# Gate, prototype distances, weights and normalisation with other steps, and new slot tables, in an eight-core network kernel

**Profile.** One profiled execution on the slowest core, in us unless ns is written; L12 is line 12 of the kernel. 1 busy time (PEld: TensorE's weight loads), 2 busy tenths in 40 slices (PEclk: granted clock), 3 DMA queues, 4 the chain that ended last, 5 costly groups with the idle time before them and its releaser, 6 DMA issues. The chain is left out here.

```text
span 503.5 us, 11235 instructions; the slowest of 8 cores (497.7 to 503.5 us)
## 1 busy us (share of the span) xinstructions
PE 402.5 (80%) x3611; PEld 278.8 (55%) x3611; DVE 240.6 (48%) x685; ACT 250.3 (50%) x864; POOL 146.4 (29%) x172
## 2 busy tenths in 40 slices
PE   1997458888997986888878189759989988989666
PEld 0864246557785765545656134336654566766545
DVE  2205556557546455857673635546243223441251
ACT  1233536687966575667642033564366467663101
POOL 4202103555525253347440010332030012130010
PEclk9979766999999897989799669987999999999877
DMA  6640012212034535020000000000000000000000
GB/s 159 136 123 1 0 29 57 58 28 70 18 85 100 154 128 125 22 64 3 1 2 0 1 0 1 2 2 1 2 1 2 2 3 2 3 2 2 21 0 23
DMA packets 20521, 18.02 MB, mean 36 GB/s; under 512 B 7536, under 2 KB 15536, under 8 KB 20208
## 3 DMA queue, kind: packets, MB, share of 16 engines
q1 hardware_dynamic: 17584, 13.10, 10.7%
q10 hardware_dynamic: 2880, 4.19, 2.7%
HBM read 7.32 MB, written 2.62 MB: 20 GB/s over the span
## 5 line engine op out<-in xcount | busy, mean ns | idle before, releaser
L1425 POOL TENSOR_TENSOR latent_p<-latent_p,latent_rinv 128x1024 f32<-128x1024 f32 (+1 forms) x48 | 76.8, 1616 | 90.5 <-DVE latent_rinv L1294 90.5
L1369 ACT ACTIVATE latent_p<-bank,latent_nmax 128x128 f32<-128x128 f32 (+3 forms) x128 | 67.5, 540 | 30.4 <-DVE latent_nmax L1289 30.0
L1289 DVE TENSOR_REDUCE latent_nmax<-bank 128x1 f32<-128x384 f32 (+3 forms) x88 | 55.0, 635 | 34.6 <-PE bank L1501 34.4
L1499 PE MATMUL bank<-latent_stack,q_stack 128*128 128x128 f32 (+3 forms) x128 | 53.3, 468 | 10.0 <-DVE lat L1273 6.2
L1511 PE MATMUL bank<-ident,latent_p 128*128 128x128 f32 x320 | 48.6, 295 | 11.0 <-POOL latent_p L1425 7.2
L1873 ACT ACTIVATE local_p<-bank,local_nmax 128x65 f32<-128x65 f32 x128 | 38.6, 315 | 30.2 <-DVE local_nmax L1779 26.6
L1511 PEld LDWEIGHTS bank<-ident,latent_p 128*128 128x128 f32 x320 | 38.0, 152 | 15.9 <-issue 15.7
L1377 ACT COPY latent_pT<-bank 128x512 f32<-128x512 f32 x56 | 32.4, 599 | 22.7 <-PE bank L1511 22.5
L1735 POOL TENSOR_TENSOR local_p<-local_p,local_rinv 128x256 f32<-128x256 f32 x32 | 19.8, 618 | 79.5 <-DVE local_rinv L1784 79.5
L372 PE MATMUL bank<-expert_w,moe_xnT 128*128 128x512 f32 x64 | 36.2, 668 | 5.2 <-ACT moe_part L329 3.9
L1499 PEld LDWEIGHTS bank<-latent_stack,q_stack 128*128 128x128 f32 x128 | 27.0, 213 | 17.4 <-issue 16.4
(11 more groups left out here) (236 smaller groups left out, 737.8 us busy)
## 6 DMA issues: line engine op xcount, KB each, us to landing
q_stack<-q_high SPq DMA_DIRECT2D x56, 64.0 KB, 2.1
q_stack<-q_low SPq DMA_DIRECT2D x56, 64.0 KB, 2.0
wqkv<-in_L_attn_w_qkv SPq DMA_DIRECT2D x3, 512.0 KB
products_per_g<-fold_buf ACTq DMA_DIRECT2D x1, 1024.0 KB, 6.1
T<-products_per_g ACTq DMA_DIRECT2D x1, 1024.0 KB, 6.1
products_per_h<-fold_buf ACTq DMA_DIRECT2D x1, 1024.0 KB, 5.1
x_res<-in_L_attn_x_bld SPq DMA_DIRECT2D x2, 256.0 KB, 4.0
expert_w<-in_L_ffn_expert_w SPq DMA_DIRECT2D x1, 512.0 KB, 9.3
```

Source lines behind the costliest of these rows:

```text
L1289: nc.vector.tensor_reduce(self.nmax[:, u % 2, j0:j1], self.scored(u, beat), AX.X, ALU.max, negate=True).then_inc(self.mx.sem, 1)
L1369: nc.scalar.activation(self.p[:, u % self.PBUFS, j, 0:n], self.scored(u, beat)[:, j - j0, :], ACT.Exp, bias=self.nmax[:, u % 2, j:j + 1], ...
L1425: nc.gpsimd.tensor_tensor(pu, pu, bc(self.rinv[:, u % 4, :], 2, end - start), ALU.mult).then_inc(self.normed.sem, 1)
L1499: nc.tensor.matmul(bank[:, j - j0, :], self.qS[:, (b * NG + g) % 2, j, qb * P:(qb + 1) * P], self.latS[:, b, 0:(qb + 1) * P], start=True, ...
```

**Old kernel.**

| what | value |
|---|---|
| time, median of 3 runs | 504.91 us (504.82 to 505.23) |
| profiled execution: its time, and the span of its slowest core | 505.18 us, 503.5 us |
| spans of the 8 cores | 497.7 to 503.5 us |
| granted TensorE clock, mean of a core | 0.905 to 0.920 |
| busy share PE, DVE, ACT, POOL | 80%, 48%, 50%, 29% |
| 15 to 70 us (start: mixture 0, weights) | PE busy 41.55 of 55 us, granted clock 0.81 |
| 250 to 300 us (between the attentions) | PE busy 32.26 of 50 us, granted clock 0.79 |
| 345 to 400 us (local attention) | PE busy 51.60 of 55 us, granted clock 0.99 |
| 400 to 460 us (local attention) | PE busy 53.22 of 60 us, granted clock 1.00 |
| 480 to 503.5 us (last prototype stage) | PE busy 15.36 of 23.5 us, granted clock 0.79 |

**Task.**

```python
x = x + 0.5 * mixture(layernorm(x));  x = x + latent_attention(layernorm(x))
x = x + 0.5 * mixture(layernorm(x));  x = x + 0.5 * prototypes(layernorm(x))
x = x + local_attention(layernorm(x)); x = x + 0.5 * prototypes(layernorm(x))

def layernorm(x): return (x - mean(x)) / sqrt(var(x) + 1e-5)

def mixture(x):                                 # 8 experts
    g = softmax(x @ gate_w + gate_b)
    w = g * (g >= 0.1)
    w = w / where(sum(w) == 0, 1, sum(w))
    return sum over e of w[:, e] * (x @ expert_w[e] + expert_b[e])

def prototypes(x):                              # 32 prototypes, rank 16
    dists = sqrt(maximum(x2 + p2 - 2 * (x @ prototypes.T), 0))
    w = softmax(-dists / t);  topw, topi = top_k(w, 2);  topw = topw / sum(topw)
    return sum of the two: topw * (A[topi] @ (B[topi] @ x) + bias[topi])
```

**Patch.** The normalisation adds epsilon (as 128 times epsilon) in one of the VectorE sums, and GpSimd's separate addition goes. The mixture's gate adds its bias on TensorE (a matmul of the identity with the bias opens the bank), takes the negated maximum on VectorE, and ScalarE does four exponentials with that maximum as bias and the sums as by-products; the threshold is compared with 0.1 times the sum instead of after a division, and the test for a zero sum goes. The prototype stage adds half the prototypes' squares on TensorE in the same way; ScalarE then forms the distances by four `Relu` activations in place of three VectorE operations. GpSimd's power over 8 columns becomes two over 4, each issued when its minimum is there. The weights take five VectorE operations in place of seven. All slot tables and the numbers of `keep_warm` matmuls are set anew, in the two attentions and the weight preparation too.

```diff
@@ Norm
-        nc.vector.tensor_tensor(self.sums[:, 2, :], self.st[:, :, 2], self.st[:, :, 5], ALU.add).then_inc(self.sums_done.sem, 1)
+        nc.vector.scalar_tensor_tensor(self.sums[:, 2, :], self.st[:, :, 2], EPS * D, self.st[:, :, 5],
+                                       ALU.add, ALU.add).then_inc(self.sums_done.sem, 1)
...
-        nc.gpsimd.tensor_tensor(self.var_eps[:, :], self.var[:, :], m.eps[:, :], ALU.add).then_inc(self.ve_done.sem, 1)
-        pool.wait_ge(self.ve_done.sem, self.ve_done.at(u))
         nc.gpsimd.tensor_tensor(self.rstd[:, :], self.var_eps[:, :], m.neg_half[:, :], ALU.pow).then_inc(self.rstd_done.sem, 1)
@@ Moe
-    TICKS = 69
-    WARM = (0, 4, 3, 0)
-    LOW_AT, HIGH_AT, LOW_OUT, HIGH_OUT, PAIR_AT, ADD_AT = (30, 44, 54, 60), (37, 43, 52, 59), (36, 44, 56, 63), (37, 44, 55, 59), (36, 51, 58, 63), (49, 63, 66, 66)
+    TICKS = 65
+    WARM = (0, 4, 2, 0)
+    LOW_AT, HIGH_AT, LOW_OUT, HIGH_OUT, PAIR_AT, ADD_AT = (26, 42, 50, 56), (30, 39, 45, 54), (28, 44, 52, 57), (34, 41, 46, 55), (42, 44, 55, 57), (54, 56, 61, 61)
@@ Moe.vector (the ticks 18 to 31 before are 18 and 22 to 27 after)
-                nc.vector.tensor_tensor(lg[:, :, :], m.side[1][:, 0:NT * NE].rearrange("p (k e) -> p k e", e=NE),
-                                        bc(m.gate_b[:, :], 1, NT), ALU.add).then_inc(gate.sem, 1)
+                nc.vector.tensor_reduce(small[:, 0, :], m.side[1][:, 0:NT * NE].rearrange("p (k e) -> p k e", e=NE),
+                                        AX.X, ALU.max, negate=True).then_inc(self.centred.sem, 1)
-                nc.vector.tensor_reduce(small[:, 0, :], lg[:, :, :], AX.X, ALU.max).then_inc(gate.sem, 1)
-                nc.vector.tensor_tensor(lg[:, :, :], lg[:, :, :], bc(small[:, 0, :], 2, NE), ALU.subtract).then_inc(self.centred.sem, 1)
-                nc.vector.tensor_reduce(small[:, 1, :], ex[:, :, :], AX.X, ALU.add).then_inc(gate.sem, 1)
-                nc.vector.reciprocal(small[:, 2, :], small[:, 1, :]).then_inc(gate.sem, 1)
-                nc.vector.tensor_tensor(ex[:, :, :], ex[:, :, :], bc(small[:, 2, :], 2, NE), ALU.mult).then_inc(gate.sem, 1)
-                nc.vector.scalar_tensor_tensor(lg[:, :, :], ex[:, :, :], GATE_MIN, ex[:, :, :],
-                                               ALU.is_ge, ALU.mult).then_inc(gate.sem, 1)
+                nc.vector.tensor_scalar(small[:, 2, :], small[:, 1, :], GATE_MIN, None, ALU.mult).then_inc(gate.sem, 1)
+                nc.vector.tensor_tensor(lg[:, :, :], ex[:, :, :], bc(small[:, 2, :], 2, NE), ALU.is_ge).then_inc(gate.sem, 1)
+                nc.vector.tensor_tensor(lg[:, :, :], lg[:, :, :], ex[:, :, :], ALU.mult).then_inc(gate.sem, 1)
                 nc.vector.tensor_reduce(small[:, 3, :], lg[:, :, :], AX.X, ALU.add).then_inc(gate.sem, 1)
-                nc.vector.scalar_tensor_tensor(small[:, 4, :], small[:, 3, :], 0.0, small[:, 3, :],
-                                               ALU.is_equal, ALU.add).then_inc(gate.sem, 1)
-                nc.vector.reciprocal(small[:, 5, :], small[:, 4, :]).then_inc(gate.sem, 1)
+                nc.vector.reciprocal(small[:, 5, :], small[:, 3, :]).then_inc(gate.sem, 1)
@@ Moe.scalar
-            elif t == 22:
+            elif t == 20:
-                nc.scalar.activation(self.ex[:, :, :], self.lg[:, :, :], ACT.Exp).then_inc(self.e_done.sem, 1)
+                for k in range(NT):
+                    last = nc.scalar.activation(self.ex[:, k, :], m.side[1][:, k * NE:(k + 1) * NE], ACT.Exp,
+                                                bias=self.small[:, 0, k:k + 1], accum_out=self.small[:, 1, k:k + 1])
+                last.then_inc(self.e_done.sem, 1)
@@ Moe.tensor
+                nc.tensor.matmul(m.side[1][:, 0:NT * NE].rearrange("p (k e) -> p k e", e=NE), m.ident[:, :], bc(m.gate_b[:, :], 1, NT),
+                                 start=True, stop=False, skip_group_check=True)
                 for k in range(NT):
                     last = nc.tensor.matmul(m.side[1][:, k * NE:(k + 1) * NE], self.xnT[:, k * P:(k + 1) * P],
-                                            m.gate_w[:, :], start=True, stop=True)
+                                            m.gate_w[:, :], start=False, stop=(k == NT - 1), skip_group_check=True)
@@ Proto
-    TICKS = 68
+    TICKS = 64
-    WARM, WARM_NORM = 6, 9
-    WEIGH_AT, DOWN_AT, TURN_AT, BACK_AT, UP_AT = (46, 51, 53, 54), (26, 50, 54, 60), (54, 57, 63, 64), (51, 56, 61, 62), (63, 65, 65, 65)
+    WARM, WARM_NORM = 14, 10
+    WEIGH_AT, DOWN_AT, TURN_AT, BACK_AT, UP_AT = (43, 46, 49, 61), (26, 46, 51, 58), (49, 55, 59, 59), (52, 54, 58, 63), (59, 61, 62, 62)
@@ Proto.vector
-                nc.vector.scalar_tensor_tensor(d2[:, :, :], m.side[1][:, 0:P].rearrange("p (k n) -> p k n", n=NPROTO),
-                                               -2.0, bc(m.proto_sq[:, :], 1, NT), ALU.mult, ALU.add).then_inc(near.sem, 1)
-                nc.vector.tensor_tensor(d2[:, :, :], d2[:, :, :], bc(self.x2[:, :], 2, NPROTO), ALU.add).then_inc(near.sem, 1)
-                nc.vector.tensor_scalar(d2[:, :, :], d2[:, :, :], 0.0, None, ALU.max).then_inc(near.sem, 1)
...
-                nc.vector.tensor_scalar(small[:, 6, :], small[:, 5, :], 1.0, None, ALU.add).then_inc(top.sem, 1)
+                nc.vector.tensor_scalar(small[:, 6, :], small[:, 5, :], 2.0, 2.0, ALU.mult, ALU.add).then_inc(top.sem, 1)
+                nc.vector.tensor_tensor(second[:, :, :], second[:, :, :], bc(small[:, 5, :], 2, NPROTO), ALU.mult).then_inc(top.sem, 1)
                 nc.vector.reciprocal(small[:, 7, :], small[:, 6, :]).then_inc(top.sem, 1)
-                nc.vector.tensor_scalar(small[:, 8, :], small[:, 7, :], 0.5, None, ALU.mult).then_inc(top.sem, 1)
-                nc.vector.scalar_tensor_tensor(small[:, 9, :], small[:, 5, :], 0.5, small[:, 7, :], ALU.mult, ALU.mult).then_inc(top.sem, 1)
-                nc.vector.tensor_tensor(first[:, :, :], first[:, :, :], bc(small[:, 8, :], 2, NPROTO), ALU.mult).then_inc(top.sem, 1)
-                nc.vector.tensor_tensor(second[:, :, :], second[:, :, :], bc(small[:, 9, :], 2, NPROTO), ALU.mult).then_inc(top.sem, 1)
-                nc.vector.tensor_tensor(self.w[:, :, :], first[:, :, :], second[:, :, :], ALU.add).then_inc(self.w_done.sem, 1)
+                nc.vector.tensor_tensor(first[:, :, :], first[:, :, :], second[:, :, :], ALU.add).then_inc(top.sem, 1)
+                nc.vector.tensor_tensor(self.w[:, :, :], first[:, :, :], bc(small[:, 7, :], 2, NPROTO), ALU.mult).then_inc(self.w_done.sem, 1)
@@ Proto.scalar
+                for k in range(NT):
+                    last = nc.scalar.activation(self.d2[:, k, :], m.side[1][:, k * NPROTO:(k + 1) * NPROTO], ACT.Relu,
+                                                bias=self.x2[:, k:k + 1], scale=-2.0)
+                last.then_inc(self.near.sem, 1)
@@ Proto.pool
-            elif t == 33:
-                pool.wait_ge(self.pair_done.sem, self.pair_done.at(use))
-                nc.gpsimd.tensor_tensor(self.dist[:, :, :], self.small[:, 0:3:2, :], m.half[:, :, :], ALU.pow).then_inc(self.dist_done.sem, 1)
+            elif t == 22:
+                pool.wait_ge(self.top.sem, self.top.at(use, 1))
+                nc.gpsimd.tensor_tensor(self.dist[:, 0, :], self.small[:, 0, :], m.half[:, 0, :], ALU.pow)
+            elif t == 29:
+                pool.wait_ge(self.top.sem, self.top.at(use, 7))
+                nc.gpsimd.tensor_tensor(self.dist[:, 1, :], self.small[:, 2, :], m.half[:, 1, :], ALU.pow).then_inc(self.dist_done.sem, 1)
@@ Proto.tensor
+                nc.tensor.matmul(m.side[1][:, 0:P].rearrange("p (k n) -> p k n", n=NPROTO), m.ident[:, :], bc(m.proto_sq[:, :], 1, NT),
+                                 start=True, stop=False, skip_group_check=True)
@@ Prepare
-    PE_AT = (17, 18, 18, 24, 34, 36, 37, 45, 45, 58, 59)
-    WARM_FIRST, WARM = 1, (7, 1, 0, 3, 6, 0, 7, 1, 1, 0, 3)
-    ACT_AT = (16, 17, 23, 24, 37, 41, 44, 46, 50, 53, 63)
+    PE_AT = (17, 18, 19, 22, 29, 30, 33, 38, 42, 56, 65)
+    WARM_FIRST, WARM = 8, (6, 0, 3, 0, 3, 6, 0, 0, 8, 2, 5)
+    ACT_AT = (22, 22, 23, 25, 35, 36, 36, 49, 51, 55, 60)
@@ Latent
-    WARM = (8, 0)
-    SIDE = (88, 96, 128)
-    PE_SCORE, PE_TURN_A, PE_TURN_B, PE_ATTEND, PE_PROJECT, PE_OUT = (0, 1, 3, 7), 0, 4, 3, 5, 4
-    ACT_EXP, ACT_COPY_A, ACT_COPY_B, ACT_Z, ACT_RAISE = (3, 3, 5, 7), 0, 6, 4, 7
-    DVE_MAX, DVE_COPY_A, DVE_COPY_B, DVE_LOWER, DVE_INVERT, DVE_ADD = (0, 2, 5, 6), 2, 7, 7, 0, 1
-    POOL_NORMALISE = 5
+    WARM = (7, 3)
+    SIDE = (84, 95, 128)
+    PE_SCORE, PE_TURN_A, PE_TURN_B, PE_ATTEND, PE_PROJECT, PE_OUT = (0, 1, 4, 5), 0, 4, 3, 5, 4
+    ACT_EXP, ACT_COPY_A, ACT_COPY_B, ACT_Z, ACT_RAISE = (3, 3, 7, 7), 2, 4, 4, 6
+    DVE_MAX, DVE_COPY_A, DVE_COPY_B, DVE_LOWER, DVE_INVERT, DVE_ADD = (0, 2, 5, 6), 0, 7, 6, 0, 0
+    POOL_NORMALISE = 2
@@ Local
-    SIDE = (88, 130)
+    SIDE = (91, 130)
-    PE_SCORE, PE_TURN, PE_ATTEND, PE_OUT, PE_PROJECT = (0, 8), 4, 15, 9, (1, 6, 6, 6, 8, 9, 12, 15)
```

(89 more changed lines are left out.)

37 lines of the change are left out of this document (9 added, 28 removed).

**After the run.** Faster: a run takes 2.6% less time than it did.

The changed kernel takes 491.5 us (median of 4 runs, 491.29 to 492.16) where the kernel before takes 505.05 us beside it; the ratio is 0.9735, with a 95% interval from 0.9704 to 0.9765.

The account below looks back on a forecast made before the run. The prediction took TensorE as nearly full through most of the span (attention), with gains only where side chains stand alone: 504.9 - 4 - 2 - 0.7 - 1 + 1.5 = 498.7 us, range 492.5 to 505.0 us.

Parts of the forecast that it names:

- The last stage: Last prototype stage: every step is on the chain of waits, so the new steps and more idle matmuls together save 4 us.
- GpSimd's addition: Last prototype stage: without GpSimd's epsilon addition the power of the distances starts 0.34 us sooner.
- the power: Last prototype stage: the 1.67 us power, split in two of about 1.02 us, hides behind the search, saving about 1.7 us.
- the weights: Last prototype stage: computing the weights loses two dependent steps, some 0.4 us.
- the clock: Last prototype stage: 14 idle matmuls for 6 bridge the wait for the weights, so transposes run faster; 1.5 us saved.
- Between the attentions: Sequence 0's prototype stage ends alone there; its 1.64 us power leaves the chain, saving about 2 us.
- The attentions and side work: Attention stages: TensorE is nearly full, so shorter side chains gain little; added matmuls and reordered loops lose 1.5 us.
- The tables: Attention loops: reordering shares a 1.5 us loss with added matmuls; at worst 0.2 us in each of 56 steps, 11 us.
- The start: First mixture, ahead of the attentions: its shorter chain saves 1 us.
- Two normalisations: Ahead of the latent and the local attention: each normalisation saves 0.34 us.

**Why the prediction was right in direction and too small by half.**

**The main cause.** The new steps, with every slot table left as it was, took 496.8 us where the kernel before took 504.8 us: 8 of the 13.5 us. They gave it in two places, about half each: the last prototype stage went from 30.1 to 25.4 us, and the second half of the latent attention, beside which a mixture and a prototype stage run, from 115.8 to 111.0 us. The other 5 us are owed to the slot tables together. With the new tables of the mixture, the prototype stage and the weight preparation as well the kernel took 496.1 us: they took time out of the latent attention and cost as much elsewhere, most of it in the local one. With the local attention's new table on top it took 488.5 us, and with the latent attention's as well, which is the change, 491.5 us. These times are those of the slowest core. On the median core of the profiled executions the steps gave 9.4 us (501.3 to 491.9 us) and the tables 2.9 us (to 489.0 us), so part of the tables' 5 us is that the slowest core lies less far behind the others.

**The last stage: forecast 4 us, measured 4.4 us (4.7 us with the new steps and all old tables). Right in size, partly by luck.** The forecast had 0.34 us for GpSimd's addition, 1.7 us for the power and 0.4 us for the weights, 2.4 us in all, and 1.5 us from the clock by way of more warm-up matmuls. By the traces of the slowest cores, the changed kernel has the weights ready 2.8 us earlier (15.8 us after the stage's start for 18.6 us). From the first transposes of the weighted products to the end it takes 8.1 us for 10.5 us, 2.4 us less, because TensorE no longer waits 3.26 us for the weights and the granted clock there is 1.00 for 0.70. Both terms were too small, and 0.7 us was lost between the two stretches, where the 14 warm-up matmuls hold the weights' transpose back by 1.0 us. Nor did these 14 bring the clock: with the 6 of before and the new steps the same stretch takes 8.1 us at a granted clock of 1.00. With the one power put back in the changed kernel the stage was 1.2 to 1.3 us longer at the same clock, not 1.7 us, since TensorE's own queue hides the rest. The Trainium skill says of this in "TensorE: Matmul & The Clock Gate", Part 1, that "the default state is throttled, and activity releases the throttle". The trace agrees: the same two groups of transposes took 1.94 us after the idle 3.26 us, at half clock, and 1.06 us without it, at full clock.

**Between the attentions: forecast 2 us, measured none. Wrong.** The forecast took the final addition of sequence 0 as the end of a chain that the power had lengthened. But by the profile before, that power ended at 262.99 us, beside the latent attention and over 10 us before the attention's last addition at 273.36 us, so it was not on the path. With one power put back in the changed kernel there was no change in that stretch or in the latent attention before it. The stretch from the attention's last addition to the stage's own stayed 6.0 us with the new steps and old tables, and also with the mixture's new table besides; with the new tables of the prototype stage and the weight preparation it became 8.2 us.

**The attentions and side work: forecast 1.5 us lost, measured a gain. This is the step that failed.** It read the attention stages as full on TensorE, from a stretch of the local one (51.6 of 55 us), and so gave shorter side chains no worth there. In the second half of the latent attention that reading did not hold: there TensorE was busy 95.1 of 115.7 us, at a granted clock of 0.90, on the slowest core of the kernel before, so it stood idle for 20.6 us. Every engine executes its attention and its side work in one order, so a side chain's wait can stand in the attention too. The steps took 4.8 us out of that half: 2.6 us with the gate's and the normalisation's steps alone, 2.2 us more with the prototype's. The first 2.6 us came with a higher granted clock (0.90 to 0.93, medians of the cores), the other 2.2 us at one no higher (0.92), so these, as far as a mean clock tells, are waiting. One step shows the clock's part: with the same matmuls it took 9.1 us or more on the six cores where the clock fell to 0.81, and 7.8 us on the two where it stayed full; with the gate's and the normalisation's steps seven cores stayed full (7.6 us). The split rests on one profiled execution of each kernel, and which single step brings the clock was not separated. In the whole change the latent attention became 8.9 us shorter and the local one 1.0 us longer, where 1.5 us were to be lost.

**The tables: forecast as a risk, or a loss of 1.5 us; measured about 5 us gained in all.** The mixture's table puts expert matmuls singly between the attention's, not in pairs. On top of the new steps that made steps 3 to 9 of the latent attention 5.4 us shorter at unchanged full clock (35.5 to 30.1 us on the slowest core): 3.3 us of TensorE's waiting, and 2.1 us of its busy time, about half of that an expert product that moved ahead of step 3. In sum it gained nothing up to step 15 (156.3 us from the kernel's start for 155.4 us); with the new tables of the prototype stage and the weight preparation as well that stretch took 150.8 us. How the gain divides between the three was not separated. But with the old tables of the attentions these three side tables made the local attention 5.7 us longer (196.8 for 191.1 us). The local attention's new table then took 7.2 us off (189.6 us), while with the old side tables that table cost 3.6 us. The latent attention's new table carried none of the gain: 504.7 us by itself, and without it the change took 488.5 us, less than with it, though the intervals of the two ratios overlap.

**The start: forecast 1 us, measured 0.8 us** by the median of the cores; the steps alone gave nothing there. Two normalisations were put at 0.34 us each, and the traces bear that out: from the statistics to the first scaled tokens the one ahead of the latent attention takes 2.31 us for 2.65 us, the one ahead of the local attention 2.29 us for 2.64 us.

**What to carry to other kernels.**

A shorter chain beside a main loop can shorten the loop itself where the loop's engines execute both in one order, by less waiting and by a clock that stays full: look in the loop's own stretches for a clock below full and for TensorE's idle share, and not at the fullest stretch. A term that is taken from the chain has to be carried on to what ends last without it; here it was TensorE's own queue of filler. A window inside a loop can become shorter because work has moved out of it, so add up the stretches on both sides. Slot tables that were fitted together are judged together: a table that made its stage 7.2 us shorter beside its partners made it 3.6 us longer beside others.

**What the runs showed of the hardware that was not expected.**

The granted clock of one stretch differed between cores that executed the same program with the same idle time just before it: in the kernel before, two cores had the same idle 1.98 us ahead of the expert matmuls, and the four records of these took 3.19 us on one, where the clock fell to half, and 1.94 us on the other, where it stayed full. TensorE's timeline on the first:

```profile
218.43 0.63 PE L1511 MATMUL bank<-ident,latent_p 128*128 128x128 f32 x4 [1.98 <-POOL latent_p L1425]
...
219.14 3.19 PE L372 MATMUL bank<-expert_w,moe_xnT 128*128 128x512 f32 x4
```

And on the other:

```profile
214.05 0.63 PE L1511 MATMUL bank<-ident,latent_p 128*128 128x128 f32 x4 [1.98 <-POOL latent_p L1425]
...
214.76 1.94 PE L372 MATMUL bank<-expert_w,moe_xnT 128*128 128x512 f32 x4
```

Four GpSimd columns raised to a power took 1.12 us and eight took 1.64 us, so two short ones cost more of the engine than a long one, and were still better where they ran behind other work: with the single one the last stage was 1.2 to 1.3 us longer.
